# Session weights gathered raw and split on chip for each group of steps, in place of a stored table of their parts

## The chip, the cores and the metric

The kernel runs on one core of one Trainium2 chip. The metric is the time of one execution on the device, in microseconds (us). Before the change the median of three executions is 1965.15 us (1964.21 to 1966.6). TensorE (PE) multiplies, VectorE (DVE), ScalarE (ACT) and GpSimd (POOL) work elementwise, SyncE (SP) issues DMAs; ACT and POOL issue some too. Each engine runs its own instructions in order, and they meet at semaphores.

## The reference

x is [32, 128, 2048]. It goes through two layers, each with a residual. The first picks LoRA factors by adapter and feeds a blockwise FFN over 16 heads with a permutation of the 2048 features. The second picks a weight matrix of 128 x 256 per batch element by session, applies gelu and a second matrix, masks by time, and feeds a linear layer whose weights are dequantized from packed integers. The part that the change touches:

```python
cmask = (jnp.arange(x.shape[1])[None, :] < channel_counts[:, None]).astype(x.dtype)
xm = x * cmask[:, :, None]
W = W_sess[session_ids]                 # one [128, 256] matrix per batch element
b = b_sess[session_ids]
h = jnp.einsum('bct,bch->bht', xm, W) + b[:, :, None]
h = jax.nn.gelu(h, approximate=False)
out = jnp.einsum('bht,hs->bst', h, W2) + b2[None, :, None]
out = out * tmask[:, None, :]
...
x = x + _L0_ffn_ref(_L0_cond_ref(x, ...), ...)
x = x + _L1_ffn_ref(_L1_cond_ref(x, ...), ...)
```

## The kernel before, in words

Products of single precision are made from parts: an operand is split into a high part (the value rounded to the matmul type fp32r) and a low part (the value less the high part), and three products are added: high by high, low by high, high by low. The weights of the sessions need this too.

Stage 0 (to about 70 us) prepares tables. Stage 1 (to about 1110 us) runs 128 steps; stage 2 is the dense layer. A step works on one of four blocks of 128 features (hq) for four batch elements; four steps make an iteration, 32 steps a quarter. The loop is unrolled by eight: step s = 8 i + k. `step` of each engine is written out with lags: in step s TensorE makes the hidden product of step s (L928), the down product of step s - 1 (`down_half`, L949), the transposition of x1 of step s - 2 (L1019), the first mixer product of item s - 6 (`mixer_hidden`, L979), the second of item s - 7 (`mixer_out`, L997), and turns y of item s - 8 (`turn_y`, L960). In quarter 0 it also makes one chunk of the next groups' LoRA product (L897), for which SP loads chunks of x (`load_chunk`, L479).

The order inside a step, as far as the change touches it. TensorE: hidden product, transposition (waits for `s_x1`), `turn_y` (waits for `s_ym`), chunk, first half of down, `mixer_hidden`, second half of down, `mixer_out`. ScalarE: `gelu` twice for each half (L1130, L1132), x1c_h (L1234), `mixer_gelu` (L1203), `copy_turned` (L1189), `store_turned`, which issues a DMA (L1211). VectorE: `apply_mask` (y_masked, L1472, waits for `mixer_out`'s product and for `turn_y`), `mixer_parts` (L1486, L1488), act_l twice (`low`, L1431), chunk sums, x1c_l (L1523), xt (L1530), and after some steps `bx_parts` (L1392 to L1398).

The weights. `w_sess` is 1024 rows (8 sessions of 128 channels) of 256 floats. At the end of stage 0 ScalarE loads it into `wraw` (L1121). In step 1 VectorE makes `w_h` and `w_l` of it (`split_w`, L1425, L1427). In step 2 ScalarE stores both, and a row of zeros, into a table in DRAM of 1025 rows of 512 floats (L1217, L1219). For every group of four batch elements POOL gathers rows by session and channel (`gather_w`, L704, four indirect DMAs), a masked channel taking the row of zeros, into `ws[:, par]`, which holds both parts; par alternates by group. The gather for group g comes at the end of POOL's iteration g - 1, behind that iteration's scatters and the gather of x (L695), and waits until the buffer's earlier group is done with (`s_m1`). TensorE waits for `s_wld` ahead of the group's first mixer product, which lies in step 4 g + 6.

Of the kernel before, what the change touches and what calls it, by code (L numbers as in the profile page):

```python
# [26 lines left out]
F32 = mybir.dt.float32  # L27
F32R = mybir.dt.float32r
# [5 lines left out]
ALU = mybir.AluOpType  # L34
ACT = mybir.ActivationFunctionType
# [111 lines left out]
def build(nc, xT, adown, bdown, up, down, w_sess, b_sess, w2, b2, qw, dense, perm, perm_row,  # L147
          adapter, session, chan_len, time_len, ident, expand, rows, out):
    with ExitStack() as top:
        def sem(name):  # L150
            return top.enter_context(nc.semaphore(name))
# [6 lines left out]
        bx_dram = nc.dram_tensor("bx_parts", [NG, 3, 2 * R, GT], BF16).ap()  # L158
        ws_dram = nc.dram_tensor("ws_parts", [NS * C + 1, 2 * HID], F32).ap()
        y_dram = nc.dram_tensor("y_rows", [NIT, P, HQ, GT], F32).ap()  # L160
# [42 lines left out]
        s_pri = sem("perm_row_loaded")  # L203
        s_wraw = sem("w_loaded")
        s_whi = sem("w_high")
# [20 lines left out]
        s_bst1 = sem("later_bx_stored")  # L226
        s_wsp = sem("w_split")
        s_wst = sem("w_stored")
        s_dhi = sem("down_high")
# [7 lines left out]
        draw0 = sb(st0, "draw0", [P, HQ, MT * P], F32)  # L237
        w_h = sb(st0, "w_h", [P, NS, HID], F32R)
        up_sb = sb(st0, "up_sb", [P, 2, 2, M], F32)
        w_l = sb(st0, "w_l", [P, NS, HID], F32R)  # L240
        gpart = sb(st0, "gpart", [P, 2, 3, 2, M], BF16)
# [18 lines left out]
        sb(st0, "under_act_l", [P, 6912], F32)  # L260
        wraw = sb(st0, "wraw", [P, NS, HID], F32)
        zrow = sb(st0, "zrow", [1, 2 * HID], F32)
# [394 lines left out]
        def _(pool):  # L657
# [41 lines left out]
            def gather_w(group, par, n):  # L699
                nc.gpsimd.tensor_copy(sw_idx[:, par, :], w_idx[:, bass.ds(group, 1), :].rearrange("p o h -> p (o h)")).then_inc(s_idx, 1)  # L700
                pool.wait_ge(s_idx, n)
                pool.sem_inc(s_seen, 1)
                for b in range(GB):
                    nc.gpsimd.indirect_dma_start(  # L704
                        ws[:, par, b, :, :].rearrange("p x h -> p (x h)").bitcast(F32), None, ws_dram[:],
                        bass.IndirectOffsetOnAxis(ap=sw_idx[:, par, b:b + 1], axis=0)).then_inc(s_wld[par], 16)
# [19 lines left out]
            def first_gather_w():  # L726

                for n in range(2):
                    pool.wait_ge(s_gst[n], 48 * EARLY // 4)
                pool.wait_ge(s_wst, 48)  # L730
                gather_w(0, 0, 3)
# [141 lines left out]
        def _(pe):  # L873
# [58 lines left out]
            def step(i, k, chunks, late):  # L932
# [30 lines left out]
                def mixer_hidden(m1, k):  # L963

                    v = UNROLL * m1[0] + m1[1]
                    par, b = m1[1] // GB, m1[1] % GB
                    if b == 0:
                        pe.wait_ge(s_wld[par], 16 * GB * (m1[0] + 1))
                        pe.wait_ge(s_xl, v + GB)
                    if now:  # L970
                        pe.wait_ge(s_gl, 2 * s + 1)
                    else:
                        pe.wait_ge(s_gl, 2 * STEPS)
                        pe.wait_ge(s_gl1, v - 1)
                    u = U[k % 2]
                    for x in range(2):
                        n = 0
                        for w, a in ((0, xch_), (1, xch_), (0, xcl_)):
                            mm = nc.tensor.matmul(u[:, x, :], ws[:, par, b, w, x * P:(x + 1) * P],  # L979
                                                  a[:, par, b, :], start=(n == 0), stop=(n == 2))  # L980
                            n += 1
                    mm.then_inc(s_m1, 1)
# [104 lines left out]
        def _(act):  # L1087
# [32 lines left out]
            act.dma_start(mask_dram[:, :], made_mask[:]).then_inc(s_mst, 16)  # L1120
            act.dma_start(wraw[:], w_sess[:].rearrange("(s c) h -> c s h", c=C)).then_inc(s_wraw, 16)  # L1121
            act.wait_ge(s_mst, 16)
# [47 lines left out]
            def step(i, k, chunks, late):  # L1170
# [36 lines left out]
                def store_turned():  # L1207
# [3 lines left out]
                    act.dma_start(y_dst.rearrange("o p k t -> (o p) k t"), y_buf.rearrange("p (k t) -> p k t", t=C)).then_inc(y_sem, 16)  # L1211

                start = i if isinstance(i, int) else None
                if (start, k) == (0, 2):
                    act.wait_ge(s_wsp, 1)
                    for x, part in enumerate((w_h, w_l)):
                        act.dma_start(ws_dram[0:NS * C, x * HID:(x + 1) * HID].rearrange("(s c) h -> c s h", c=C),  # L1217
                                      part[:].bitcast(F32)).then_inc(s_wst, 16)
                    act.dma_start(ws_dram[NS * C:NS * C + 1, :], zrow[:]).then_inc(s_wst, 16)  # L1219
                if (start, k) == (0, 6):  # L1220
                    act.wait_ge(s_wst, 48)
                if now:
# [14 lines left out]
                if ty:  # L1237
                    copy_turned()
                    store_turned()
                if not now and k == 6:  # L1240
                    act.wait_ge(s_m1, STEPS)
                    for par in range(2):
                        act.wait_ge(s_x1st[par], 16 * HQ * NIT // 2)
                    q_operand(0, 0, True)
                    y_high(0, 0, True)
# [57 lines left out]
        def _(dve):  # L1303
# [13 lines left out]
            def tables():  # L1317
# [10 lines left out]
                own(v.tensor_scalar(cmask[:], cl_i[:], rows_sb[:, 0:1], None, ALU.is_gt))  # L1328
                own(v.memset(zrow[:], 0.0))
                own(v.scalar_tensor_tensor(nzero[:], dense_sb[:, 1, :], -1.0, dense_sb[:, 0, :], ALU.mult, ALU.mult))  # L1330
# [90 lines left out]

            def split_w():

                dve.wait_ge(s_wraw, 16)
                v.tensor_copy(w_h[:], wraw[:]).then_inc(s_whi, 1)  # L1425
                dve.wait_ge(s_whi, 1)
                v.tensor_tensor(w_l[:], wraw[:], w_h[:].bitcast(F32), ALU.subtract).then_inc(s_wsp, 1)  # L1427

            def low(par, slot, done_sem):
# [30 lines left out]
            def step(i, k, chunks, late):  # L1460
# [40 lines left out]
                if now:  # L1501
# [5 lines left out]
                    if late is not None:  # L1507
                        dve.wait_ge(s_lg, late + 1)
                        wait(dve, s_lgs, late)
                        v.tensor_copy(lgrest[:], YP).then_inc(s_lge, 1)  # L1510
                    if isinstance(i, int) and (i, k) == (0, 1):
                        split_w()
                        dve.wait_ge(s_wsp, 1)
                    dve.wait_ge(s_gl, 2 * s + 2)
                    low(k % 2, 1, s_gs)
                if isinstance(i, int) and (i, k) == (0, 6):
                    dve.wait_ge(s_wst, 48)
                if tx:
# [6 lines left out]
                if dn:  # L1525
                    j = UNROLL * dn[0] + dn[1]
                    par, hq = dn[1] // HQ, dn[1] % HQ
                    dve.wait_ge(s_dn, j + 1)
                    dve.wait_ge(s_xld[par], 16 * HQ * (dn[0] + 1))
                    v.tensor_tensor(xt[:, par, hq, :], xt[:, par, hq, :], DN, ALU.add).then_inc(s_x1, 1)  # L1530
                if chunks and chunks[-1][1] == HQ - 1:
                    bx_parts(chunks[-1][0], chunk_parity(k))
# [158 lines left out]
```

## Time and profile before

| | |
|---|---|
| median of three executions | 1965.15 us (1964.21 to 1966.6) |
| profiled execution | 1957.14 us, its span 1955.4 us |
| mean granted TensorE clock | 0.975 |
| PE, DVE, ACT, POOL busy | 94%, 75%, 65%, 39% of the span |
| DMA | 404.22 MB |

The profile is of one execution. Busy time is that of instructions on an engine, without issues and waits. In a timeline each line gives start, duration, engine (a q behind it marks its sequencer, which issues DMAs), line of the kernel, operation, what it writes and reads, how often, and in brackets the idle time ahead of it and what ended it. Times count from the start of the span.

### The profile page before, as it was taken

How to read it: one execution, taken by the hardware profiler on the slowest of the kernel's cores; microseconds unless marked ns; L12 is line 12 of the kernel's file. 1: busy time of each engine (PE TensorE's matmuls, PEld its weight loads, DVE VectorE, ACT ScalarE, POOL GpSimd, SP SyncE). 2: the span in 40 equal slices, each digit the busy share in tenths (PEclk: the TensorE clock that was granted, in tenths of full speed). 3: DMA queues.
4: the chain of work that ended last, by engine and by line, in shares of the span. 5: the costliest groups of instructions: out<-in, count | busy, mean ns of one | idle time of the engine just before them, and what ended most of it. 6: DMA issues, size and time to landing. Idle time of an engine off the chain costs nothing.

```text
span 1955.4 us, 37537 instructions
## 1 busy us (share of the span) xinstructions
PE 1845.7 (94%) x10784; PEld 1502.6 (77%) x10785; DVE 1466.5 (75%) x2078; ACT 1271.9 (65%) x1703; POOL 767.1 (39%) x781
## 2 busy tenths in 40 slices
PE   3488999999999999999999899999999999999996
PEld 1266777888887888888888688788888788878885
DVE  3357787888888888888888768985486738773677
ACT  0255667878777788888888455666575657555654
POOL 4156564777777655466455365100010101010001
PEclk8589999999999999999999999999999999999998
DMA  8867787765566656675456597776486746683575
GB/s 266 262 212 252 239 251 224 201 185 179 182 186 202 187 161 184 182 200 161 147 162 188 183 324 244 234 232 215 134 263 189 262 141 212 202 288 114 191 235 194
DMA packets 230216, 404.22 MB, mean 207 GB/s; under 512 B 25729, under 2 KB 101377, under 8 KB 227650
## 3 DMA queue, kind: packets, MB, share of 16 engines
q1 hardware_dynamic: 106160, 206.12, 34.6%
q0 software_dynamic: 48128, 156.05, 24.3%
q10 hardware_dynamic: 75794, 40.47, 7.0%
q8 instruction: 60, 0.98, 0.2%
q14 instruction: 74, 0.61, 0.1%
HBM read 292.58 MB, written 109.92 MB: 206 GB/s over the span
## 4 chain that ended last, share of the span: by engine, by line
PE 62%; DVE 4%; issue 2%; DMA 1%; POOL 1%; ACT 0%; DVEq 0%; ACTq 0%; SPq 0%; POOLq 0%
PE psum L1072 19%; PE psum L1074 19%; PE psum L949 9%; PE psum L979 5%; PE psum L997 4%; PE psum L928 3%; PE psum L960 2%; PE psum L1019 1%; DVE yl L1458 1%; DVE out_rows L1606 1%; DVE part L1593 0%; DMA qraw<-qw,qidx 0%; DVE act_l L1431 0%; DVE qraw L1439 0%; DVE y_sum L1450 0%
## 5 line engine op out<-in xcount | busy, mean ns | idle before, releaser
L1072 PE MATMUL psum<-yh,qf 128*128 128x512 f32 x1792 | 702.4, 392 | 11.3 <-DVE yl L1458 4.4
L1074 PE MATMUL psum<-yl,qf 128*128 128x512 f32 x1792 | 701.0, 391 | 0.0
L1072 PEld LDWEIGHTS psum<-yh,qf 128*128 128x128 f32 x1792 | 338.0, 189 | 88.2 <-DVE dense_t L1584 6.0
L1130 ACT ACTIVATE act_h<-psum 128x1024 fp32r<-128x1024 f32 x256 | 263.7, 1030 | 205.5 <-PE psum L928 202.5
L1074 PEld LDWEIGHTS psum<-yl,qf 128*128 128x128 f32 x1792 | 338.4, 189 | 69.1
L1431 DVE TENSOR_TENSOR act_l<-act_raw,act_h 128x1024 fp32r<-128x1024 f32 x256 | 331.8, 1299 | 61.6 <-ACT act_raw L1132 60.3
L949 PE MATMUL psum<-act_h,dwt 128*128 128x512 f32 x1024 | 339.1, 413 | 4.4 <-issue 2.8
L854 POOL DMA_DIRECT2D out<-out_rows x128 | 69.3, 541 | 667.3 <-DVE out_rows L1610 652.3
L1151 ACT ACTIVATE qf<-qi 128x1024 fp32r<-128x1024 int8 x160 | 171.6, 1073 | 181.1 <-PE psum L1074 150.0
L1132 ACT ACTIVATE act_raw<-psum 128x1024 f32<-128x1024 f32 x256 | 264.5, 1033 | 0.0
L712 POOL DMA_INDIRECT x_rows<-xt,step_x_idx x128 | 143.8, 1124 | 210.8 <-DVE xt L1530 172.6
L949 PEld LDWEIGHTS psum<-act_h,dwt 128*128 128x128 f32 x1024 | 184.1, 191 | 51.5 <-issue 20.8
L949 PE MATMUL psum<-act_l,dwt 128*128 128x512 f32 x512 | 202.8, 396 | 0.0
L1203 ACT ACTIVATE act_raw<-psum,bias_v 128x512 f32<-128x512 f32 x256 | 162.3, 687 | 51.2 <-PE psum L979 48.9
L1458 DVE TENSOR_TENSOR yl<-y_sum,yh 128x512 fp32r<-128x512 f32 x160 | 119.8, 749 | 96.8 <-ACT yh L1168 96.6
L704 POOL DMA_INDIRECT ws<-ws_parts,step_w_idx x128 | 155.3, 1214 | 54.9 <-issue 28.0
L695 POOL DMA_INDIRECT xt<-xT,step_x_idx x128 | 151.4, 1183 | 56.6 <-issue 27.8
L928 PEld LDWEIGHTS psum<-bxw,gw 112*128 x2048 | 120.1, 98 | 56.8 <-issue 53.4
L928 PE MATMUL psum<-bxw,gw 112*128 112x128 bf16 x2048 | 145.5, 222 | 18.2 <-issue 13.4
L1488 DVE TENSOR_TENSOR mixer_l<-act_raw,mixer_h 128x1024 fp32r<-128x1024 f32 x125 | 157.8, 1262 | 4.3
L979 PE MATMUL psum<-x1c_h,ws 128*128 128x512 f32 x512 | 159.3, 392 | 0.3 <-issue 0.3
L1472 DVE SCALAR_TENSOR_TENSOR y_masked<-psum,b_sb,time_mask 128x512 f32<-128x512 f32 x128 | 96.0, 750 | 76.4 <-PE psum L997 59.5
(122 smaller groups left out, 2796.1 us busy)
## 6 DMA issues: line engine op xcount, KB each, us to landing
y_raw_a<-y_rows SPq DMA_DIRECT2D x240, 256.0 KB, 4.4
y_raw_b<-y_rows SPq DMA_DIRECT2D x144, 256.0 KB, 4.4
xch<-xT SPq DMA_DIRECT2D x64, 512.0 KB, 5.2
x1r<-x_rows SPq DMA_DIRECT2D x128, 256.0 KB, 4.7
out<-out_rows POOLq DMA_DIRECT2D x128, 256.0 KB, 4.2
y_rows<-y_turned_even ACTq DMA_DIRECT2D x60, 256.0 KB
y_rows<-y_turned_odd ACTq DMA_DIRECT2D x60, 256.0 KB, 4.2
gw<-g_parts SPq DMA_DIRECT2D x48, 256.0 KB, 6.5
```

The source lines that it names most:

```text
L704: nc.gpsimd.indirect_dma_start(ws[:, par, b, :, :].rearrange("p x h -> p (x h)").bitcast(F32), None, ws_dram[:], bass.IndirectOffsetOnAxis ...
L928: mm = nc.tensor.matmul(u[:, m, b * C:(b + 1) * C], g_tile, bxw[0:KG, k // HQ, b * C:(b + 1) * C], start=True, stop=True)
L949: mm = nc.tensor.matmul(DN, dwt[:, hq, w, m, :], a[:, dn[1] % 2, m // 2, m % 2, :], start=(m == 0 and n == 0), stop=(m == MT - 1 and n == 2))
L979: mm = nc.tensor.matmul(u[:, x, :], ws[:, par, b, w, x * P:(x + 1) * P], a[:, par, b, :], start=(n == 0), stop=(n == 2))
L1072: nc.tensor.matmul(psum[:, n, :], qf[:, x % QF, n * P:(n + 1) * P], yh[:, x % 4, :], start=first_mm, stop=False, skip_group_check=True)
L1074: mm = nc.tensor.matmul(psum[:, n, :], qf[:, x % QF, n * P:(n + 1) * P], yl[:, x % 4, :], start=False, stop=kk == HK - 1, skip_group_check ...
L1130: nc.scalar.activation(ah[:, k % 2, part, :, :], U[(k + part) % 2], ACT.Gelu)
L1132: nc.scalar.activation(raw[:, part, :, :], U[(k + part) % 2], ACT.Gelu).then_inc(s_gl, 1)
L1151: nc.scalar.activation(qf[:, x % QF, :], qi[:, QHOME[p], kk, :], ACT.Copy).then_inc(s_qf, 1)
L1203: a = nc.scalar.activation(raw[:, mixer_slot(k, now), x, :], U[k % 2][:, x, :], ACT.Gelu, bias=bias_v[:, x, bass.ds(b, 1)])
L1431: v.tensor_tensor(al[:, par, slot, :, :], raw[:, slot, :, :], ah[:, par, slot, :, :].bitcast(F32), ALU.subtract).then_inc(done_sem, 1)
L1488: v.tensor_tensor(rest[:] if now or k % 2 == 0 else rest, raw[:, mixer_slot(k - 1, now or k == 0), :, :], (high[:] if now or k % 2 == 0 el ...
```

## The change

`wraw`, `w_h`, `w_l`, `split_w` and the three stores go. ScalarE instead copies `w_sess` from DRAM to the table, now 1025 rows of 256 floats, at the end of stage 0, and the row of zeros. A gather brings the raw rows into the half of `ws` that holds the low part. For each group, behind its `store_turned` of every step 4 j, ScalarE waits for the gather and copies the raw values to the high half (`w_high`); VectorE, behind xt of that step, waits for it and subtracts in place. Buffer parity 1 is split at k = 0 (not in step 0), parity 0 at k = 4: 32 times in all, the last one in the tail behind step 127. TensorE waits for `s_wsp` (the subtraction) in place of `s_wld`.

```diff
-        ws_dram = nc.dram_tensor("ws_parts", [NS * C + 1, 2 * HID], F32).ap()
+        ws_dram = nc.dram_tensor("w_rows", [NS * C + 1, HID], F32).ap()
...
                     nc.gpsimd.indirect_dma_start(
-                        ws[:, par, b, :, :].rearrange("p x h -> p (x h)").bitcast(F32), None, ws_dram[:],
+                        ws[:, par, b, 1, :].bitcast(F32), None, ws_dram[:],
                         bass.IndirectOffsetOnAxis(ap=sw_idx[:, par, b:b + 1], axis=0)).then_inc(s_wld[par], 16)
...
-                pool.wait_ge(s_wst, 48)
+                pool.wait_ge(s_wst, 32)
                 gather_w(0, 0, 3)
...
                     if b == 0:
-                        pe.wait_ge(s_wld[par], 16 * GB * (m1[0] + 1))
+                        pe.wait_ge(s_wsp, 2 * m1[0] + (par + 1))
                         pe.wait_ge(s_xl, v + GB)
...
             act.dma_start(mask_dram[:, :], made_mask[:]).then_inc(s_mst, 16)
-            act.dma_start(wraw[:], w_sess[:].rearrange("(s c) h -> c s h", c=C)).then_inc(s_wraw, 16)
+            act.dma_start(ws_dram[0:NS * C, :], w_sess[:]).then_inc(s_wst, 16)
+            act.wait_ge(s_zr, 1)
+            act.dma_start(ws_dram[NS * C:NS * C + 1, :], zrow[:, 0:HID]).then_inc(s_wst, 16)
...
+                def w_high():
+
+                    par, nth = (1, i) if k == 0 else (0, i + 1)
+                    act.wait_ge(s_wld[par], 16 * GB * nth)
+                    nc.scalar.activation(ws[:, par, :, 0, :], ws[:, par, :, 1, :].bitcast(F32), ACT.Copy).then_inc(s_whi, 1)
+
...
-                if (start, k) == (0, 2):
-                    act.wait_ge(s_wsp, 1)
-                    for x, part in enumerate((w_h, w_l)):
-                        act.dma_start(ws_dram[0:NS * C, x * HID:(x + 1) * HID].rearrange("(s c) h -> c s h", c=C),
-                                      part[:].bitcast(F32)).then_inc(s_wst, 16)
-                    act.dma_start(ws_dram[NS * C:NS * C + 1, :], zrow[:]).then_inc(s_wst, 16)
...
                 if ty:
                     copy_turned()
                     store_turned()
+                if (k == 0 and start != 0) or (k == HQ and now):
+                    w_high()
...
-            def split_w():
-
-                dve.wait_ge(s_wraw, 16)
-                v.tensor_copy(w_h[:], wraw[:]).then_inc(s_whi, 1)
-                dve.wait_ge(s_whi, 1)
-                v.tensor_tensor(w_l[:], wraw[:], w_h[:].bitcast(F32), ALU.subtract).then_inc(s_wsp, 1)
...
-                    if isinstance(i, int) and (i, k) == (0, 1):
-                        split_w()
-                        dve.wait_ge(s_wsp, 1)
...
                     v.tensor_tensor(xt[:, par, hq, :], xt[:, par, hq, :], DN, ALU.add).then_inc(s_x1, 1)
+                if (k == 0 and not (isinstance(i, int) and i == 0)) or (k == HQ and now):
+                    par, count = (1, 2 * i) if k == 0 else (0, 2 * i + 1)
+                    dve.wait_ge(s_whi, count)
+                    v.tensor_tensor(ws[:, par, :, 1, :], ws[:, par, :, 1, :].bitcast(F32), ws[:, par, :, 0, :].bitcast(F32),
+                                    ALU.subtract).then_inc(s_wsp, 1)
                 if chunks and chunks[-1][1] == HQ - 1:
                     bx_parts(chunks[-1][0], chunk_parity(k))
```

The rest of the diff renames buffers that keep their places and gives the row of zeros a semaphore of its own (`s_zr`).

## Rows read from the trace of the kernel before

**Rows 1.** The page, first part: busy us (share of the span) xinstructions of each engine

```profile
PE 1845.7 (94%) x10784; PEld 1502.6 (77%) x10785; DVE 1466.5 (75%) x2078; ACT 1271.9 (65%) x1703; POOL 767.1 (39%) x781
```

**Rows 2.** Stretches, quarters 0-3: length, PE PEld DVE ACT POOL busy, clock, DMA, GB/s

```profile
165.00:360.00 195.00, 190.67 (x1624) 154.13 (x1622) 154.71 (x217) 136.14 (x183) 104.16 (x106) 1.00 0.79 241
360.00:606.00 246.00, 244.91 (x1573) 199.88 (x1572) 215.29 (x268) 192.47 (x259) 179.43 (x162) 1.00 0.65 189
606.00:842.00 236.00, 234.38 (x1529) 194.56 (x1527) 203.46 (x256) 190.76 (x256) 144.63 (x133) 1.00 0.60 180
842.00:1069.00 227.00, 226.99 (x1492) 189.12 (x1492) 196.40 (x248) 184.74 (x248) 130.44 (x117) 1.00 0.55 167
```

**Rows 3.** The page's costliest groups: busy us, mean ns of one, idle before

```profile
L1151 ACT ACTIVATE qf<-qi 128x1024 fp32r<-128x1024 int8 x160 | 171.6, 1073 | 181.1 <-PE psum L1074 150.0
...
L1488 DVE TENSOR_TENSOR mixer_l<-act_raw,mixer_h 128x1024 fp32r<-128x1024 f32 x125 | 157.8, 1262 | 4.3
```

**Rows 4.** Timeline across one step boundary in quarter 3, and the next boundary

```profile
863.08 0.69 DVE L1530 TENSOR_TENSOR xt<-xt,psum 128x512 f32<-128x512 f32 x1
...
863.72 0.55 ACTq L1211 DMA_DIRECT2D y_rows<-y_turned_even  x1
...
864.24 1.07 PE L928 MATMUL psum<-bxw,gw 112*128 112x128 bf16 x16
864.53 0.75 DVE L1472 SCALAR_TENSOR_TENSOR y_masked<-psum,b_sb,time_mask 128x512 f32<-128x512 f32 x1 [0.77 <-PE psum L997]
...
864.90 1.03 ACT L1130 ACTIVATE act_h<-psum 128x1024 fp32r<-128x1024 f32 x1 [1.34 <-PE psum L928]
...
865.59 0.60 PE L960 MATMUL psum<-ident_sb,y_masked 128*128 128x128 f32 x4
...
868.71 1.23 DVE L1431 TENSOR_TENSOR act_l<-act_raw,act_h 128x1024 fp32r<-128x1024 f32 x1 [0.30 <-ACT act_raw L1132]
...
871.52 1.07 PE L928 MATMUL psum<-bxw,gw 112*128 112x128 bf16 x16
```

**Rows 5.** Timeline of the start: ScalarE's last store, and TensorE's waits for DMA

```profile
95.90 1.60 ACTq L1219 DMA_DIRECT2D ws_parts<-zrow  x1
...
108.32 0.64 PE L897 MATMUL psum<-xch,b_selected 128*32 128x128 f32 x16 [1.02 <-DMA xch<-xT]
...
113.72 2.22 PE L928 MATMUL psum<-bxw,gw 112*128 112x128 bf16 x16 [1.79 <-DMA bxw<-bx_parts]
...
118.46 1.08 PE L897 MATMUL psum<-xch,b_selected 128*32 128x128 f32 x16 [1.59 <-DMA xch<-xT]
```

**Rows 6.** TensorE's waits, 165 to 362 us: us in total, times, longest

```profile
PE psum L897 <- DMA xch<-xT: 4.1, 6, 1.4
```

**Rows 7.** Timeline of quarter 0: the last part of bx, and its store

```profile
281.33 0.29 DVE L1398 TENSOR_TENSOR bxp<-bx_sb,bxp 128x128 bf16<-128x128 f32 x1
...
283.02 2.16 POOL L452 DMA_DIRECT2D bx_parts<-bxp  x3
```

**Rows 8.** Timeline of quarter 1: VectorE beside a POOL operation

```profile
432.41 2.03 POOL L764 TENSOR_TENSOR late_g_parts<-late_g_rest,late_g_parts 128x512 bf16<-128x512 f32 x1
...
433.33 2.19 DVE L1431 TENSOR_TENSOR act_l<-act_raw,act_h 128x1024 fp32r<-128x1024 f32 x1
```

**Rows 9.** Timeline: first gather of groups 10 and 11, ScalarE's store, group 16's last

```profile
450.48 1.64 POOL L704 DMA_INDIRECT ws<-ws_parts,step_w_idx  x1 [0.79 <-POOL step_w_idx L700]
...
480.55 1.64 POOL L704 DMA_INDIRECT ws<-ws_parts,step_w_idx  x1 [0.79 <-POOL step_w_idx L700]
...
643.61 0.55 ACTq L1211 DMA_DIRECT2D y_rows<-y_turned_even  x1
...
648.22 0.95 POOL L704 DMA_INDIRECT ws<-ws_parts,step_w_idx  x1 [0.30 <-issue]
```

**Rows 10.** Timeline of the tail of stage 1, behind the last whole step

```profile
1081.51 0.69 DVE L1486 CAST act_h<-act_raw 128x1024 fp32r<-128x1024 f32 x1
...
1081.96 0.58 ACTq L1211 DMA_DIRECT2D y_rows<-act_raw  x1
```

More of the change, by code:

```diff
@@ L203, in build @@
         s_pri = sem("perm_row_loaded")
-        s_wraw = sem("w_loaded")
         s_whi = sem("w_high")
@@ L227, in build @@
         s_wsp = sem("w_split")
+        s_zr = sem("zero_row_made")
         s_wst = sem("w_stored")
@@ L237, in build @@
         draw0 = sb(st0, "draw0", [P, HQ, MT * P], F32)
-        w_h = sb(st0, "w_h", [P, NS, HID], F32R)
+        sb(st0, "over_draw", [P, NS, HID], F32)
         up_sb = sb(st0, "up_sb", [P, 2, 2, M], F32)
-        w_l = sb(st0, "w_l", [P, NS, HID], F32R)
+        sb(st0, "over_up", [P, NS, HID], F32)
         gpart = sb(st0, "gpart", [P, 2, 3, 2, M], BF16)
@@ L260, in build @@
         sb(st0, "under_act_l", [P, 6912], F32)
-        wraw = sb(st0, "wraw", [P, NS, HID], F32)
+        sb(st0, "under_zrow", [P, NS, HID], F32)
         zrow = sb(st0, "zrow", [1, 2 * HID], F32)
@@ L1211, in store_turned @@
                     act.dma_start(y_dst.rearrange("o p k t -> (o p) k t"), y_buf.rearrange("p (k t) -> p k t", t=C)).then_inc(y_sem, 16)
+                def w_high():
+                    par, nth = (1, i) if k == 0 else (0, i + 1)
+                    act.wait_ge(s_wld[par], 16 * GB * nth)
+                    nc.scalar.activation(ws[:, par, :, 0, :], ws[:, par, :, 1, :].bitcast(F32), ACT.Copy).then_inc(s_whi, 1)
                 start = i if isinstance(i, int) else None
-                if (start, k) == (0, 2):
-                    act.wait_ge(s_wsp, 1)
-                    for x, part in enumerate((w_h, w_l)):
-                        act.dma_start(ws_dram[0:NS * C, x * HID:(x + 1) * HID].rearrange("(s c) h -> c s h", c=C),
-                                      part[:].bitcast(F32)).then_inc(s_wst, 16)
-                    act.dma_start(ws_dram[NS * C:NS * C + 1, :], zrow[:]).then_inc(s_wst, 16)
                 if (start, k) == (0, 6):
-                    act.wait_ge(s_wst, 48)
+                    act.wait_ge(s_wst, 32)
                 if now:
@@ L1328, in tables @@
                 own(v.tensor_scalar(cmask[:], cl_i[:], rows_sb[:, 0:1], None, ALU.is_gt))
-                own(v.memset(zrow[:], 0.0))
+                v.memset(zrow[:], 0.0).then_inc(s_zr, 1)
                 own(v.scalar_tensor_tensor(nzero[:], dense_sb[:, 1, :], -1.0, dense_sb[:, 0, :], ALU.mult, ALU.mult))
@@ L1516, in step @@
                 if isinstance(i, int) and (i, k) == (0, 6):
-                    dve.wait_ge(s_wst, 48)
+                    dve.wait_ge(s_wst, 32)
                 if tx:
```

## The prediction

> **What bounds the kernel now.** I read the page's first part first: TensorE is busy 94% of the span, VectorE 75%, ScalarE 65% [rows 1]. An average says little here, so next come the stretches: stage 1 (about 70 to 1110 us, the only stage that the change touches) by its quarters. TensorE works 190.67 of 195 us in quarter 0, 244.91 of 246 in quarter 1, 234.38 of 236 in quarter 2 and 226.99 of 227 in quarter 3, all at the full granted clock [rows 2]. TensorE sets the pace, and whatever makes it wait in those stretches is added to the time. VectorE is busy 87% of quarter 3 and ScalarE 81%: there is room on average, but the question is where in a step the room lies.
>
> The timeline of one step boundary answers that [rows 4]. A step lasts 871.52 - 864.24 = 7.28 us. TensorE opens it with the hidden product (L928), and after it turns y (L960 at 865.59), for which VectorE must have masked y. VectorE ends the old step with xt (L1530, to 863.77), is idle 0.77 us until TensorE's mixer output, and masks y from 864.53 to 865.28. So y_masked is ready only 0.31 us before TensorE wants it. ScalarE ends its step with the issue of the y store (L1211, to 864.27) and is idle until the first gelu at 864.90. These three gaps, 0.77 on VectorE, 0.63 on ScalarE, 0.31 ahead of TensorE, are what the new work must fit in.
>
> **The change, part by part.**
>
> *The split per group.* One ScalarE copy and one VectorE subtraction of 128x1024 in each of the 32 groups of four steps, 64 instructions. The nearest rows: ScalarE from SBUF to fp32r 1.07 us (L1151), VectorE subtraction of two SBUF operands of this size 1.23 us at its least and 1.26 in the mean (L1488) [rows 3]. As busy time that is 34 + 39 us, and by the average it would fit. In order it does not. The copy stands behind store_turned, so it starts at about 864.27 + 0.1 and ends at 865.44. VectorE's subtraction waits for it (s_whi), and behind that wait stands the next step's y_masked, which would have started at 864.53. Subtraction 865.47 to 866.70, y_masked to 867.45, and L960, which waits for s_ym, starts at 867.5 in place of 865.59 [rows 4]. TensorE stands still for 1.9 us, and everything behind it in its queue with it: the down product and the mixer's. After that the slip is made good: gelu0 is late by 865.44 - 864.90 = 0.5 us only, its result is wanted after the turned y and half of the down product, and VectorE, 2.1 us late, meets a TensorE 1.9 us late. Nothing makes up TensorE's 1.9 us in the rest of the step. Bounds: 1.6 us when the engines hand over with no gap, 2.9 when the subtraction is slowed as act_l is beside POOL (2.19 us [rows 8] for 1.23 [rows 4]).
>
> Of the 32 splits, the one behind step 4 meets no y_masked (the first is in step 8) and hides in the start's waits; those behind steps 8, 12, ... 124, thirty of them, each give a stall in the step after; the last one lies in the tail. 30 x 1.9 = 57 us.
>
> *What swallows part of it.* A stall is free where TensorE would have waited anyway. In quarter 0 six waits for x chunks make 4.1 us [rows 6]. They hang on a chain that begins with bx parts on VectorE (ready at 281.62), whose store POOL issues only at 283.02, since it is busy with gathers until then [rows 7]. With the step of the stall 1.9 us longer, POOL is free first, and the store slips by 0.5 us only; so up to 1.4 us per group comes back. The gathers of the weights also shrink from 256 KB to 128 KB each (row bytes halved by the diff). I take all 4 us; all idle time of that quarter is 4.3 [rows 2]. In quarters 1 and 2 there are 1.1 and 1.6 us of idle time, and I take 2 of them as swallowed. Together -6.
>
> *The tail.* Behind step 128 the copy follows the store at 1081.96 + 0.58, ends at 1083.7, the subtraction at 1084.9, and the next mixer part (L1486), which began at 1081.51, begins 3.4 us late [rows 10]. This part of the kernel runs from VectorE to TensorE and back, so I count all 3.4 us (bounds 0 and 4.5).
>
> *The start.* Gone are split_w on VectorE, which ran beside TensorE's down product, and three stores of ScalarE with 2 MB, the last issued from 95.90 to 97.50 [rows 5]. In their place 1 MB goes from w_sess to the table in DRAM where 1 MB went into SBUF: about the same bytes at about 62 us. No transfer from DRAM to DRAM stands in the trace; I bound it by -1 and +3 us and take 0. The 2 MB less matter, as from 95 to 120 us TensorE waits three times for DMA: 1.02 and 1.59 us for x chunks and 1.79 us for bxw [rows 5], sum 4.4. I take 4 us back. Bounds: 0, and 10 if the granted clock, which is at its low level behind the wait at 113.7, stays high too (that L928 takes 2.22 us there and 1.07 at 871.52 [rows 4, 5]).
>
> *DMA bytes.* 128 gathers of 128 KB less are 16.8 MB of 404. Transfers hide in quarters 1 to 3 [rows 2], so nothing is counted beyond the above. POOL issues as many gathers of as many rows: no change there.
>
> *Contention.* Beside POOL's L764 (two SBUF operands) VectorE's act_l took 2.19 us [rows 8] where it takes 1.23 elsewhere [rows 4]. Some new subtractions of quarter 1 will meet such a neighbour, but so far mixer_l and act_l meet them, and they move away by 2 us. I take +1 us in all, bounds -3 and +8 (8 groups x 1 us).
> The Trainium skill, "SBUF — State Buffer", on engine port contention, says that a VectorE instruction with two SBUF inputs and a GpSimd instruction that reads SBUF exclude each other for their whole length. By that rule each subtraction of quarter 1 that meets a POOL instruction would wait for it to end and the change would cost some 6 to 8 us more than the sum below. The trace agrees in kind: act_l is nearly doubled beside L764.
>
> **Sum.** 57 - 6 + 3.4 - 4 + 1 = +51.4 us. The profiled execution took 1957.1 us (span 1955.4 and 1.7 around it), so it becomes 2008.5; it lies 8 us under the median of the runs shown, 1965.15, whose successor is 1965.15 + 51.4 = 2016.5 us.
>
> **The rivals.**
>
> *Gathers that land late.* ScalarE now waits for a group's weights at the end of step 4j, where TensorE needs them only in step 4j + 2, and a wait there stops all gelus. For group 16 the last gather is issued from 648.22 to 649.18 while ScalarE would be free at 644.16 [rows 9]: with 3 to 4 us to land, a wait of 7 to 9 us, once, and 1 to 2 us for groups 13 to 15. Against it: POOL lags in quarter 1 because its own round takes 480.55 - 450.48 = 30.07 us [rows 9], as long as TensorE's; with 1.9 us more per round for TensorE, POOL gains 1.8 us a round for eight rounds and arrives early. If it holds all the same: +8 to +12, about 2026 us.
>
> *The port holds.* Each subtraction of quarter 1 (and some mixer_l behind it) is lengthened by 1 us as act_l is [rows 8]: 8 x 1 less the 1 counted, about 2023 us.
>
> *VectorE's gaps take it.* If the subtraction found its copy done in time, it would fill the 0.77 us ahead of y_masked and the 0.30 ahead of the second act_l [rows 4], and only 1.23 - 1.07 = 0.2 us would be left per group: 30 x 0.2 + 3.4 - 4, about 1971 us. Against it: the copy stands behind the issue that ends at 864.27, and VectorE can't start before 865.4.
>
> *Not slower: the bytes win.* The place is the start and quarter 0, where TensorE waits for chunks and bxw: 4.4 us up to 120 us and 4.1 us later [rows 5, 6], and the half-speed stretch behind 113.7, some 6 us. If these all go and the stalls are hidden as in the rival before, the time is 1965 - 14 + 9, about 1960 us. It decides from the point where a stall is under 0.3 us. The boundary rows speak against it by a factor of six.
>
> *The split does not do what it says*, that is, TensorE's wait for s_wsp comes later than that for the gathers: the subtraction ends in the first half of step 4j + 1 (866.70 for a step begun at 864.24), the use is in step 4j + 2, a whole step of 7.28 us later. That would show as waits of L979 on VectorE; it has no chance of its own in the list.
>
> **How the numbers follow.** Stalls of 1.9 us as summed: 0.68, 2016.5 us, its own range 1997 to 2024 (stall 1.6: -9; start -6 more; swallowed 4 more; upward 8 from contention). Late gathers on top 0.07; the port 0.08; VectorE's gaps take it 0.09; the bytes win 0.04; other ways that leave it unchanged 0.04. The range 1990 to 2030 leaves out the last three, 0.17. What a measurement of this kernel can tell from no change is about 0.2%, 4 us. Faster 0.04, within it 0.04, slower 0.92.
>
> **What would show it.** In the profile after: L960 with idle time ahead of it released by y_masked, about 1.8 us some 30 times and in every fourth step (4j + 1); y_masked released by the new subtraction; the subtraction's own idle time released by ScalarE's copy; step periods of 7.28, 9.2, 7.28, 7.28 in quarter 3; TensorE idle about 15 us in each of quarters 2 and 3 where it was 2 at most. The start up to step 8 some 4 us shorter; chunk waits of quarter 0 down from 4.1 us. Group 16's copy would show the wait for DMA if the gathers are late. The prediction is wrong if y_masked still starts right behind the mixer output in steps 4j + 1, or if the clock falls in stage 1 because of the stalls.

## The result and the profile after

The changed kernel takes 2016.57 us in the median (2012.03 to 2018.74, four runs) where the kernel before takes 1964.68 us (1960.44 to 1966.6, four runs). The ratio is 1.0264, with a 95% interval of 1.0238 to 1.0291: slower by 2.6%. The profiled execution took 2014.52 us with a span of 2012.8 us, 57.4 us over the span of before.

First the waits of TensorE in the changed kernel from 120 to 1130 us: what waited for whom, us in total, times, the longest.

```profile
PE psum L960 <- DVE y_masked L1469: 51.5, 30, 1.9
PE psum L897 <- DMA xch<-xT: 3.8, 7, 0.8
PE psum L928 <- DMA bxw<-bx_parts: 2.5, 1, 2.5
PE psum L1019 <- DVE xt L1524: 0.9, 2, 0.7
```

Thirty waits, one for each group, at the turned y. The boundary between step 88 and step 89, as [rows 4] show one before; the new instructions are L1219 (the copy) and L1528 (the subtraction):

```profile
820.19 0.68 DVE L1524 TENSOR_TENSOR xt<-xt,psum 128x512 f32<-128x512 f32 x1
...
820.80 0.55 ACTq L1213 DMA_DIRECT2D y_rows<-y_turned_even  x1
...
821.18 1.07 PE L928 MATMUL psum<-bxw,gw 112*128 112x128 bf16 x16
821.47 1.06 ACT L1219 ACTIVATE ws<-ws 128x1024 fp32r<-128x1024 f32 x1 [0.84 <-ACT y_turned_even L1191]
...
822.44 1.01 ACT L1132 ACTIVATE act_h<-psum 128x1024 fp32r<-128x1024 f32 x1
822.57 1.23 DVE L1528 TENSOR_TENSOR ws<-ws 128x1024 fp32r<-128x1024 f32 x1 [1.70 <-ACT ws L1219]
...
823.71 0.74 DVE L1469 SCALAR_TENSOR_TENSOR y_masked<-psum,b_sb,time_mask 128x512 f32<-128x512 f32 x1
...
824.52 0.92 PE L960 MATMUL psum<-ident_sb,y_masked 128*128 128x128 f32 x4 [1.83 <-DVE y_masked L1469]
...
825.09 1.20 PE L949 MATMUL psum<-act_h,dwt 128*128 128x512 f32 x2
...
829.37 0.62 PE L949 MATMUL psum<-act_h,dwt 128*128 128x512 f32 x2
```

The copy starts 0.12 us behind the issue of the store and lasts 1.06 us. VectorE, done with xt at 820.87, stands 1.70 us until the copy is made, subtracts, and masks y from 823.71; the mixer output that this mask waits for was there since 821.3. TensorE, which had transposed x1, stands 1.83 us. ScalarE's next gelu (L1132) begins at once behind the copy, as its product was there. By TensorE's hidden product (L928) the steps of quarter 3 take 9.2 to 9.3, 7.4 to 7.5, 7.3 and 7.3 us in turn, as the prediction has them.

The quarters, bounded by about the same steps as [rows 2], and the stretch of one granted-clock dip behind the wait above (columns as in [rows 2]):

```profile
165.00:364.00 199.00, 187.86 (x1598) 151.82 (x1597) 156.71 (x223) 138.55 (x185) 103.62 (x108) 1.00 0.72 225
364.00:625.00 261.00, 246.72 (x1567) 199.55 (x1565) 226.09 (x273) 199.23 (x265) 185.62 (x167) 0.99 0.56 162
625.00:879.00 254.00, 239.39 (x1540) 197.47 (x1539) 212.39 (x267) 198.88 (x265) 138.91 (x125) 0.99 0.51 148
879.00:1123.00 244.00, 229.93 (x1490) 189.87 (x1488) 205.01 (x258) 192.87 (x257) 128.25 (x117) 0.99 0.45 135
...
824.00:828.00 4.00, 3.48 (x11) 2.90 (x12) 3.97 (x6) 2.67 (x4) 2.20 (x3) 0.60 0.04 8
828.00:832.00 4.00, 4.00 (x18) 3.13 (x17) 1.89 (x3) 1.76 (x3) 3.38 (x4) 0.98 0.55 146
```

TensorE is idle 14 us in each of quarters 1 to 3 where it was 1.1, 1.6 and 0.0. VectorE's share of busy time in quarter 3 even fell, to 84% from 87%: that quarter is longer, and VectorE is not the engine that is full. The column of the clock reads 0.99 where it read 1.00. Behind the wait at 824.52 the clock is granted at 0.60 of full speed over 4 us, that is, at the lower level of 1.2 GHz for most of them, and L949 takes 1.20 us where the same pair takes 0.62 at 829.37.

By the first gelu of a step, before and after, the 57.4 us arise so (the marks are read from L1130 before and L1132 after, in time order):

| stretch | summed ahead | measured |
|---|---|---|
| up to step 8 | -4 | 147.47 - 152.83 = -5.4 |
| step 8 to 32, six stalls | 6 x 1.9 - 4 = +7.4 | +7.2 |
| step 32 to 64, eight stalls | 15.2 - 1 + 1 = +15.2 | +16.8 |
| step 64 to 96, eight | 15.2 - 1 = +14.2 | +17.3 |
| step 96 to 127, eight | +15.2 | +17.2 |
| tail and stage 2 | +3.4 | +4.2 |
| sum | +51.4 | +57.4 |

Four dips of the clock lie in stage 1 of this execution, one in quarter 1, two in quarter 2, one in quarter 3, each right behind a wait of L960 for y_masked. Another profiled execution of the same kernel (`a_change_again` below, span 2009.8 us) has the same 51.5 us of waits and two dips, both in quarter 3. Its quarters 1 to 3 give +15.2, +14.1 and +18.6 us by the same marks. So the two quarters without a dip came out as summed, and the number of dips changes from execution to execution. The dips of both, first those of the execution above (columns as in [rows 2]):

```profile
439.10:442.50 3.40, 3.40 (x8) 2.07 (x7) 3.37 (x5) 1.70 (x3) 1.03 (x1) 0.50 0.33 99
698.50:701.90 3.40, 3.40 (x10) 2.75 (x9) 3.37 (x4) 1.71 (x3) 2.25 (x3) 0.50 0.13 20
824.80:828.20 3.40, 3.40 (x11) 2.75 (x10) 3.37 (x4) 1.88 (x3) 2.24 (x3) 0.50 0.12 22
1077.40:1080.80 3.40, 3.40 (x10) 2.66 (x9) 3.15 (x4) 0.63 (x2) 3.08 (x2) 0.51 0.28 77
...
884.70:888.10 3.40, 3.40 (x11) 2.73 (x10) 3.37 (x3) 1.80 (x3) 3.31 (x3) 0.50 0.20 77
1011.00:1014.40 3.40, 3.40 (x11) 2.76 (x10) 3.37 (x4) 1.88 (x3) 2.24 (x3) 0.50 0.13 18
```

### The profile page after: what moved, and what is told of

Its sections match the earlier page's. It is cut to its first block, busy times and chain, and to the rows that moved or that the text cites. A ratio compares the mean times of both kernels' runs of the same rounds, so it can differ in the third digit from the quotient of the medians.

```text
span 2012.8 us, 37648 instructions
## 1 busy us (share of the span) xinstructions
PE 1851.4 (92%) x10784; PEld 1503.1 (75%) x10785; DVE 1497.5 (74%) x2108; ACT 1303.4 (65%) x1735; POOL 764.5 (38%) x781
## 4 chain that ended last, share of the span: by engine, by line
PE 69%; ACT 7%; issue 6%; DVE 5%; DMA 4%; ACTq 1%; SPq 1%; POOL 0%; DVEq 0%; POOLq 0%
PE psum L1072 18%; PE psum L1074 18%; PE psum L949 12%; PE psum L979 7%; PE psum L997 6%; PE psum L928 3%; PE psum L960 3%; ACT act_raw L1134 2%; DMA xch<-xT 2%; ACT ws L1219 2%; PE psum L1019 1%; DVE y_masked L1469 1%; ACT act_raw L1205 1%; DMA x1r<-x_rows 1%; ACTq L1213 1%
## 5 line engine op out<-in xcount | busy, mean ns | idle before, releaser
L1132 ACT ACTIVATE act_h<-psum 128x1024 fp32r<-128x1024 f32 x256 | 262.9, 1027 | 154.1 <-PE psum L928 152.8
L949 PE MATMUL psum<-act_h,dwt 128*128 128x512 f32 x1024 | 341.4, 415 | 0.0
L949 PEld LDWEIGHTS psum<-act_h,dwt 128*128 128x128 f32 x1024 | 185.8, 193 | 46.5 <-issue 15.4
L949 PE MATMUL psum<-act_l,dwt 128*128 128x512 f32 x512 | 203.8, 398 | 0.0
L704 POOL DMA_INDIRECT ws<-w_rows,step_w_idx x128 | 143.3, 1119 | 54.9 <-issue 28.3
L928 PEld LDWEIGHTS psum<-bxw,gw 112*128 x2048 | 117.9, 98 | 55.5 <-issue 53.4
L928 PE MATMUL psum<-bxw,gw 112*128 112x128 bf16 x2048 | 141.7, 221 | 18.7 <-issue 14.8
L1469 DVE SCALAR_TENSOR_TENSOR y_masked<-psum,b_sb,time_mask 128x512 f32<-128x512 f32 x128 | 95.8, 749 | 59.4 <-PE psum L997 57.8
```

Of the source, the lines that this page charges most:

```text
L928: mm = nc.tensor.matmul(u[:, m, b * C:(b + 1) * C], g_tile, bxw[0:KG, k // HQ, b * C:(b + 1) * C], start=True, stop=True)
L949: mm = nc.tensor.matmul(DN, dwt[:, hq, w, m, :], a[:, dn[1] % 2, m // 2, m % 2, :], start=(m == 0 and n == 0), stop=(m == MT - 1 and n == 2))
L1132: nc.scalar.activation(ah[:, k % 2, part, :, :], U[(k + part) % 2], ACT.Gelu)
```

## The experiments

All start from the changed kernel. Times are medians, with the kernel before run beside them on the same chip; a single run is named as one. The chips differ by a few us, so differences between runs of different sections are rough.

### Where the subtraction stands

```diff
+                def w_low():
+
+                    par, count = (1, 2 * i) if k == 1 else (0, 2 * i + 1)
+                    dve.wait_ge(s_whi, count)
+                    v.tensor_tensor(ws[:, par, :, 1, :], ws[:, par, :, 1, :].bitcast(F32), ws[:, par, :, 0, :].bitcast(F32),
+                                    ALU.subtract).then_inc(s_wsp, 1)
+
                 if now and ym_item:
                     apply_mask()
+                if now and ((k == 1 and not (isinstance(i, int) and i == 0)) or k == HQ + 1):
+                    w_low()
                 if m2:
                     mixer_parts()
...
-                if (k == 0 and not (isinstance(i, int) and i == 0)) or (k == HQ and now):
-                    par, count = (1, 2 * i) if k == 0 else (0, 2 * i + 1)
-                    dve.wait_ge(s_whi, count)
```

> The changed kernel, with VectorE's subtraction moved from the end of step 4j to behind y_masked of step 4j + 1; nothing else. Theory (the cost is y_masked queued behind a wait for ScalarE's copy): the waits of L960 for y_masked, 51.5 us in the changed kernel, fall under 10 us, because y_masked no longer stands behind the wait; VectorE's own 1.2 us is mostly covered, leaving at most 0.3 us in step 4j + 2. Time 1960 to 1970 us. Rival (it is VectorE's load, 1.23 us in a step with 1.0 us of gaps, wherever it stands): TensorE waits in other places, L1019 or L949 for VectorE, and the time stays over 1985 us. Rival (the time is in the raw gathers or the copy on ScalarE): no change, 2016 us.

Measured: 1957.47 us beside 1961.6, ratio 0.9989 (0.997 to 1.0007), no difference from the kernel before, and a little under the expected range. The 2.6% are gone with the same instructions on the same engines, one of them moved by one place in VectorE's queue. The waits of TensorE, 120 to 1075 us:

```profile
PE psum L897 <- DMA xch<-xT: 4.0, 6, 1.2
PE psum L1019 <- DVE xt L1535: 3.9, 6, 1.9
PE psum L928 <- DMA bxw<-bx_parts: 3.2, 1, 3.2
PE psum L997 <- DVE late_g_rest L1518: 2.7, 5, 0.9
...
```

No wait of L960 at all in that stretch. VectorE's load shows in the two small rows for L1019 and L997. The longest, 1.9 us, is this (the subtraction is L1492 here):

```profile
846.32 1.27 POOL L738 TENSOR_TENSOR dwt<-draw,dwt 128x512 fp32r<-128x512 f32 x1
846.51 2.16 DVE L1492 TENSOR_TENSOR ws<-ws 128x1024 fp32r<-128x1024 f32 x1
...
849.31 1.96 DVE L1485 TENSOR_TENSOR mixer_l<-act_raw,mixer_h 128x1024 fp32r<-128x1024 f32 x1
...
850.26 2.15 POOL L738 TENSOR_TENSOR dwt<-draw,dwt 128x512 fp32r<-128x512 f32 x1
...
855.89 1.11 PE L1019 MATMUL psum<-ident_sb,xt 128*128 128x128 f32 x4 [1.91 <-DVE xt L1535]
```

Where POOL makes the down parts for quarter 3, VectorE's subtractions from SBUF take 2.16 and 1.96 us for 1.23, and TensorE pays 1.91 us.

A second time, with five rounds:

> The changed kernel with the subtraction in one piece behind y_masked of step 4j + 1, again, beside the two halves on one chip: 1954 to 1961 us, 4 us or so under the kernel before, which the first time could not be told from no change.

Measured: 1959.81 us beside 1960.38, ratio 0.9994 (0.9976 to 1.0011). The 4 us under the kernel before are not shown; it is as fast, and no more can be said.

### Where the copy stands

```diff
                 if m1:
                     mixer_gelu()
+                if (k == 0 and start != 0) or (k == HQ and now):
+                    w_high()
                 if ty:
                     copy_turned()
                     store_turned()
-                if (k == 0 and start != 0) or (k == HQ and now):
-                    w_high()
```

> The changed kernel, with ScalarE's copy ahead of copy_turned and store_turned in its step; the subtraction stays where it is. Theory: the copy ends 1.3 us earlier against the step, so that the subtraction waits for it 0.4 us and y_masked of step 4j + 1 ends 0.8 us late: L960 waits some 0.5 us in each of 30 steps, 15 us in all, and the time is about 1978 us (1970 to 1986). Rival (VectorE's load, not the order on ScalarE): no change, 2016 us. Rival (ScalarE's load delays the gelus): 2016 us or more, with TensorE waiting for ScalarE.

Measured: 1978.86 us beside 1961.6, ratio 1.0108 (1.0061 to 1.0154). TensorE's waits for y_masked up to the end of its stage 1 (120 to 1075 us) fall from 51.5 to 17.9 us, most of them now 0.25 to 0.39 us. The largest is another thing:

```profile
PE psum L960 <- DVE y_masked L1469: 17.9, 28, 5.1
...
580.06 0.95 POOL L704 DMA_INDIRECT ws<-w_rows,step_w_idx  x1 [0.31 <-issue]
586.88 1.06 ACT L1219 ACTIVATE ws<-ws 128x1024 fp32r<-128x1024 f32 x1 [4.74 <-DMA ws<-w_rows,step_w_idx]
587.96 1.23 DVE L1528 TENSOR_TENSOR ws<-ws 128x1024 fp32r<-128x1024 f32 x1 [5.06 <-ACT ws L1219]
...
589.91 1.11 PE L960 MATMUL psum<-ident_sb,y_masked 128*128 128x128 f32 x4 [5.11 <-DVE y_masked L1469]
```

A gather that lands late: ScalarE waits 4.74 us for the weights, in quarter 1, where POOL lags. That is the rival of late gathers. In the changed kernel the copy waits for a DMA once, 1.8 us, and that is in the start, at 116.72; in quarter 1 it never does. Here it does four times, 7.6 us in all, but this copy also stands earlier in its step. The run with the copy alone (below) has the copy where the change has it and no stalls, and there it waits 3.26 us in quarter 1. So without the stalls the gathers do come late; that the stalls give POOL the time is the likely reading.

Both moves together:

> The changed kernel with both moves: ScalarE's copy ahead of copy_turned, and the subtraction behind y_masked of the next step. Theory: with y_masked out of the way the copy's place no longer decides; the subtraction waits for it no more (2.8 us in all in the run with the late subtraction), but a copy ahead of copy_turned stands in the way of TensorE's next turned y only where a gather is late. Time within 4 us of the late subtraction alone, 1954 to 1962 us. Rival: the copy ahead costs TensorE waits for y_turned, over 1965 us.

Measured: 1961.11 us beside 1960.38, ratio 1.0004 (0.9984 to 1.0023), the upper end of what was expected and not apart from the late subtraction alone (1959.81 on the same chip). Once L960 waited 2.9 us for y_turned, as a late gather stood ahead of copy_turned.

### Each half of the new work alone

```diff
-                if (k == 0 and start != 0) or (k == HQ and now):
-                    w_high()
...
-                    par, count = (1, 2 * i) if k == 0 else (0, 2 * i + 1)
-                    dve.wait_ge(s_whi, count)
-                    v.tensor_tensor(ws[:, par, :, 1, :], ws[:, par, :, 1, :].bitcast(F32), ws[:, par, :, 0, :].bitcast(F32),
+                    par = 1 if k == 0 else 0
+                    dve.wait_ge(s_wld[par], 16 * GB * (i if k == 0 else i + 1))
+                    v.tensor_tensor(ws[:, par, :, 0, :], ws[:, par, :, 1, :].bitcast(F32), ws[:, par, :, 1, :].bitcast(F32),
                                     ALU.subtract).then_inc(s_wsp, 1)
```

> The changed kernel without ScalarE's copy: VectorE subtracts at the end of step 4j as in the change, two operands from SBUF of the same size, but waits for the gather alone. The high part is not made (the subtraction's result stands in its place), so the mixer product has other operands; the instructions on TensorE are the same. Theory: the subtraction starts at once behind xt, ends about 1.2 us later, 0.45 us behind the start that y_masked had; L960 waits 0.1 to 0.2 us, under 6 us in all; time 1960 to 1968 us. Rival (VectorE's load by itself stops TensorE): waits of L960 over 30 us, time over 1990 us.

Measured, one run: 1968.59 us (median of before on that chip 1961.6), just over the upper end of what was expected. The waits, 120 to 1075 us:

```profile
PE psum L960 <- DVE y_masked L1467: 7.9, 9, 3.3
PE psum L897 <- DMA xch<-xT: 5.3, 6, 1.5
```

Against the run with no split (below) it is 18 us, and the two together cost 62: VectorE's own time at that place is a smaller part, and L960 waits far less for it, 7.9 us for 51.5, though more than the 6 expected. By the marks of the two profiles half of it, 9 us, lies in quarter 1, and there the longest wait, 3.3 us, comes with one late gather. The rest lies in the start, quarter 3 and the tail, some 3 to 4 us each, and can't be told apart by one run.

```diff
-                        pe.wait_ge(s_wsp, 2 * m1[0] + (par + 1))     # and no subtraction on VectorE
+                        pe.wait_ge(s_whi, 2 * m1[0] + (par + 1))
```

> The changed kernel without VectorE's subtraction: ScalarE copies as in the change, TensorE waits for the copy. The low part stays the raw value, so the mixer product has other operands; the instructions on TensorE are the same. Theory: ScalarE's first gelu of step 4j + 1 begins 0.5 us later and its result is wanted later still, so TensorE waits for nothing new; time 1957 to 1963 us. Rival (the 32 copies of 1.06 us on ScalarE stop the gelus): TensorE waits 0.5 us or more in 31 steps, time 1975 us or more.

Measured, one run: 1950.42 us. Less than the 1957 to 1963 expected, as the rest of the change gives more than was summed (below). The copies themselves, 32 of 1.06 us on ScalarE, stop TensorE only once, and there by a late gather:

```profile
578.55 1.06 ACT L1219 ACTIVATE ws<-ws 128x1024 fp32r<-128x1024 f32 x1 [3.26 <-DMA ws<-w_rows,step_w_idx]
...
581.49 0.73 PE L979 MATMUL psum<-x1c_h,ws 128*128 128x512 f32 x2 [1.32 <-ACT act_raw L1134]
```

```diff
-                        pe.wait_ge(s_wsp, 2 * m1[0] + (par + 1))     # neither copy nor subtraction
+                        pe.wait_ge(s_wld[par], 16 * GB * (m1[0] + 1))
-                mm = nc.tensor.matmul(u[:, x, :], ws[:, par, b, w, x * P:(x + 1) * P],
+                mm = nc.tensor.matmul(u[:, x, :], ws[:, par, b, 1, x * P:(x + 1) * P],
```

> The changed kernel with neither the copy nor the subtraction: raw gathers only, TensorE waits for the gather, and the mixer product reads the raw half as both parts (so its value lacks the split). Same instructions on TensorE. This is the change without its new work: all that it gives. Theory: the start's 5 us and some of the x chunk waits; 1955 to 1961 us where the kernel before has 1961 to 1965, and within 2 us of the run with the copy alone. Rival (raw gathers give nothing): 1962 us or more.

Measured: 1950.39 us beside 1964.17, ratio 0.9937 (0.992 to 0.9955), the same as the copy alone, and below the expected range too. This is what the raw table gives: 9 to 16 us by the interval, 8.3 by the two profiled executions (spans 1955.4 and 1947.1). The changed kernel in the same call:

> The changed kernel as it is, as the yardstick for the three beside it on one chip: 2012 to 2019 us.

Measured: 2012.76 us beside 1964.17, ratio 1.0257 (1.0231 to 1.0283). So the split costs 2012.76 - 1950.39 = 62.4 us and the rest of the change gives back 13.8.

### A longer copy

```diff
+                    nc.scalar.activation(ws[:, par, :, 0, :], ws[:, par, :, 1, :].bitcast(F32), ACT.Copy).then_inc(s_w2, 1)
+                    act.wait_ge(s_w2, 2 * i if k == 0 else 2 * i + 1)
                     nc.scalar.activation(ws[:, par, :, 0, :], ws[:, par, :, 1, :].bitcast(F32), ACT.Copy).then_inc(s_whi, 1)
```

> The changed kernel with ScalarE's copy made twice, one behind the other, before VectorE is released. Theory: the wait of L960 grows by one copy, 1.06 us and some 0.05 us between the two, in each of 30 steps, from 51.5 to about 85 us, and the tail by 1 us more: 2050 us. If TensorE, once stopped, had slack behind L960, it would grow less, 2035 us or under. Rival (the stalls come from VectorE's load): 2016 us.

Measured, one run: 2079.93 us, 30 us over what was expected. The waits came out as expected, 30 of them and 85.1 us; the time did not. The mean granted clock says where the rest lies (cores; then the stretch 364 to 1150 us, columns as in [rows 2]):

```profile
core 0: 2078.2 us, clock 0.956
...
364.00:1150.00 786.00, 719.83 (x4434) 586.07 (x4433) 624.05 (x768) 595.68 (x784) 430.32 (x398) 0.95 0.49 141
```

The changed kernel from 364 to 1123 us was granted 0.99. One wait of this run, and what followed it:

```profile
837.94 0.66 PE L961 MATMUL psum<-ident_sb,y_masked 128*128 128x128 f32 x4 [2.78 <-DVE y_masked L1472]
838.35 0.70 PE L950 MATMUL psum<-act_h,dwt 128*128 128x512 f32 x2
...
840.27 1.05 PE L980 MATMUL psum<-x1c_h,ws 128*128 128x512 f32 x2
```

The third line is L980's pair of products, 0.62 us at full clock and 1.05 here. The span grew by 2078.2 - 2012.8 = 65.4 us, the waits by 85.1 - 51.5 = 33.6; 31.8 us are left. The share of the clock lost in the stretch, (0.99 - 0.95) x 786 = 31 us, is of that size. The figures have two digits only, and over the whole span the same reckoning, with 0.956 here and 0.974 in the changed kernel, gives 39 us. So the clock accounts for the rest in size, not to the us.

### The start

```diff
+                if (start, k) == (0, 2):      # two stores of 1 MB, to a table that nobody reads
+                    for x in range(2):
+                        act.dma_start(spare_dram[:, x * HID:(x + 1) * HID].rearrange("(s c) h -> c s h", c=C),
+                                      bcol[:].rearrange("p k f -> p (k f)").rearrange("p (s h) -> p s h", h=HID)).then_inc(s_spare, 16)
                 if (start, k) == (0, 6):
                     act.wait_ge(s_wst, 32)
+                    act.wait_ge(s_spare, 32)
```

> The changed kernel with two stores of 1 MB (of bcol, in rows of 1 KB, to a spare table in DRAM) issued by ScalarE in step 2, where the kernel before issues its two. Theory (the start's gain of 5.4 us up to step 8 comes from the 2 MB that no longer stand ahead of the chunks and of bx): step 8's first gelu comes 3 to 6 us later than in the changed kernel, and the time is 2 to 6 us over it. Rival (the gain comes from split_w, gone from VectorE, or from the raw table's shorter way): no difference.

Measured: 2018.1 us (2015.28 to 2019.32) beside the change's 2012.76 (2011.48 to 2015.32) and 1964.17 of before; ratios 1.0284 (1.0258 to 1.0309) and 1.0257, whose intervals overlap. TensorE's waits go the same way: from 80 to 150 us TensorE waits 11.8 us for x chunks and 6.8 for bxw, where the change run beside it waits 8.9 and 4.8:

```profile
PE psum L899 <- DMA xch<-xT: 11.8, 7, 3.3
PE psum L930 <- DMA bxw<-bx_parts: 6.8, 2, 3.4
```

The stores of this run were issued at 81 us, 14 us earlier than those of the kernel before, as they need not wait for split_w, so the match is of bytes and not of place. But the first gelu of step 8 comes at 149.60 us, where the change run beside it has 148.37: 1.2 us later, and not the 3 to 6 expected. So the time and the waits speak for some 5 us and the mark that the expectation named does not. Whether the 2 MB make the start's gain is open.

### Two halves

```diff
+                def w_low(half):
+
+                    par, count = (1, 2 * i) if k == 1 else (0, 2 * i + 1)
+                    own_b = slice(2 * half, 2 * half + 2)
...
                     apply_mask()
+                if now and split:
+                    w_low(0)
                 if m2:
                     mixer_parts()
...
                     bx_parts(chunks[-1][0], chunk_parity(k))
+                if split:
+                    w_low(1)
```

> The changed kernel with the subtraction in two halves of 128x512: batch elements 0 and 1 behind y_masked of step 4j + 1, elements 2 and 3 at the end of that step, where VectorE is idle 0.7 us ahead of the next y_masked; TensorE waits for each where it first reads it. Theory (what is left in the run with the late subtraction is VectorE's 1.2 us in a step with 1.0 us of gaps, and the port that it shares with POOL): the second half, 0.7 us, lies in the gap, so the waits of L1019 for xt go and nothing else comes; time 1951 to 1957 us, 2 to 6 us under the late subtraction in one piece. Rival (what is left is ScalarE's copy and the gathers): no change against the one piece.

Measured: 1958.8 us beside 1960.38, ratio 0.9987 (0.9969 to 1.0004), 1.0 us under the one piece on the same chip where 2 to 6 were expected. L1019 waits 1.8 us for 4.5, but L960 waits 5.3 us again, so little is won. Against the kernel before this is 0.9987, and the run with no split 0.9937: half a per cent, some 10 us by the medians and 4 by the spans of the two profiled executions, is left of what the raw table gives. The copy alone cost nothing in its one run, so the subtraction is the likely taker; no run here isolates it at this place.

## Why the time came out, point by point

*The mechanism held.* The step named was y_masked of step 4j + 1, queued behind VectorE's wait for the copy, and TensorE's L960 behind it. The trace shows it 30 times; moving the subtraction by one place removes all of it, making the copy earlier removes two thirds of the waits, making it longer adds 1.12 us a time where 1.1 was expected, and of the halves alone (one run each) the copy costs nothing and the subtraction 18 us of the 62. So VectorE's load is not the cause of the stalls; it keeps a small part of the cost.

*1.9 us a stall.* L960 starts 824.52 - 821.18 = 3.34 us into its step in the boundary shown, where it started 865.59 - 864.24 = 1.35 us in [rows 4]: 1.99 us late. Groups of quarter 3 without a clock dip lost 1.8 to 2.0 us. The idle time ahead of L960 is smaller, 51.5 / 30 = 1.72 us in the mean, since it counts from the end of the transposition, over which L960 used to begin.

*Swallowed, 6 us: the size held, one reason did not.* In quarter 0 the chunk waits fell from 4.1 us [rows 6] to 3.2 us, not to nothing as the sum has it. The quarter's sum came out all the same (+7.2 for +7.4). The run with no split has 1.2 us less than the kernel before in that quarter, and the idle time at L960 is 7.9 us for five waits, 1.6 each; how the rest divides was not told apart. In quarters 1 and 2 the 2 us swallowed less the 1 us of contention are borne out by the execution without a dip there, +15.2 and +14.1 us for +15.2 and +14.2. POOL now waits for bxp, 10.2 us in five waits, so it is free sooner, as was argued.

*Clock dips: the step that failed.* The prediction named a falling clock in stage 1 because of the stalls as a sign that it is wrong, and by this sign it was: it put the dips at nothing. The clock fell four times in stage 1 from 157 to 1123 us, each time behind a stall, where it had not fallen at all. Each dip is 3.4 us at half speed and costs 1.7 us (group times of 3.6 to 3.7 us over before, instead of 1.8 to 2.0), 6 to 7 us together. That is the excess of the profiled execution, 57.4 us for 51.4; with two dips the other execution is 54.4 us over the span of before.

*The start, -4: measured -5.4* here and -4.5 in the other profiled execution.

*The medians met by luck.* The forecast was 2016.5 us and the median 2016.57, but the dips were not in the sum, and the same kernel has 2012.76 on another chip. On that chip, by the medians, the split cost 62.4 us for 59.4 summed (57 + 3.4 + 1, less 2 swallowed in quarters 1 and 2), and the rest of the change gave 13.8 for 8 (4 in the start, 4 in quarter 0). The two errors have opposite signs. By the profiled executions the rest gave 8.3, so whether that term was too small is open.

*The tail, 3.4:* L960 waits 3.58 us there for y_masked, and the subtraction, beside a POOL operation, took 1.83 us for 1.23.

*Contention, +1 us.* In the place that the change gives it the subtraction seldom meets POOL: of 32 two are lengthened, to 1.67 us in quarter 2 and 1.83 in the tail, and none in quarter 1, so the rival's 8 us did not come. In the late place it took up to 2.40 us. The one in the tail, and the POOL operation that it met:

```profile
1136.55 1.05 POOL L836 CAST qi<-qraw 128x1024 int8<-128x1024 int32 x1
...
1136.85 1.83 DVE L1528 TENSOR_TENSOR ws<-ws 128x1024 fp32r<-128x1024 f32 x1 [2.09 <-ACT ws L1219]
```

It ends at 1138.68, 1.08 us behind the end of POOL's cast. By the Trainium skill, "SBUF — State Buffer", section "Who interferes with whom", a VectorE instruction with two SBUF inputs contends with a GpSimd instruction that reads SBUF, and the second one to issue is blocked. The trace agrees here: the subtraction began 0.30 us behind the cast and took 0.6 us longer than alone.

*Late gathers.* The changed kernel shows no copy of quarter 1 that waits for its gather, group 16's neither; its one such wait, 1.8 us, is in the start. The reason given, that POOL catches up when TensorE is slower, is borne out from the other side: with the copy alone, and so no stalls, a copy in the same place waits 3.26 us in quarter 1. The 3 to 4 us that the prediction took for a gather to land were an estimate; where a copy waited for it in the early-copy run, the last gather's issue ended at 581.01 and the copy began at 586.88, up to 5.9 us later.

## What to carry to other kernels

The split, 1.2 us a group on an engine that is 87% busy, cost some 10 us or less over the run without it in one place of the queue and 62 us in the place before (ratios to the kernel before 0.9989 and 1.0264). Read which instruction stands behind the new wait in the same queue, and who waits for that one. Put an instruction that waits for another engine behind the last one whose result the busiest engine is about to want, not ahead of it; the deadline of the new work (here a whole step later) tells how far it can go. Removing a stall takes slack from whoever profited by it, so look for the next late transfer, as in the run with the copy alone.

## What the runs showed that was not expected

The price of a stall on TensorE is not its length alone. With waits of 1.7 us on the average, 30 in the changed kernel, the granted clock fell to the lower level behind four of them in one execution and behind two in another, for 3.4 us each time, and each such dip cost 1.7 us more. With waits of 2.8 us (one run) the clock fell behind most of them, and the span grew by some 32 us more than the waits did. The kernel with no split and the copy alone had none between 150 and 1100 us. So a sum of idle times was too low here wherever the clock fell.
